# The loop over the five middle rounds of a four-layer graph network, written out on all engines

**Profile.** How to read it: one execution, slowest core, us unless ns; L and a number is a source line. 1 busy time by engine, 2 the same in 40 slices (tenths; PEclk the granted TensorE clock), 3 DMA queues, 4 the chain that set the end, 5 groups by cost and what they waited for, 6 DMA issues and landing times. The chain is left out here.

```text
span 1511.2 us, 46310 instructions
## 1 busy us (share of the span) xinstructions
PE 1386.5 (92%) x18300; PEld 1163.5 (77%) x18300; DVE 1263.0 (84%) x2677; ACT 1127.7 (75%) x1410; POOL 583.2 (39%) x758
## 2 busy tenths in 40 slices
PE   7899999999999989999899998999899998987673
PEld 4566978788787978879787887879688796877673
DVE  3447889998899889998799987999789988897697
ACT  5467769885897859985698857978599867975292
POOL 1221342525253541544325252445425535261314
PEclk9899999999999999999999999999999999997886
DMA  3203033120613125040431206122160403201050
GB/s 127 74 1 120 27 91 93 56 87 6 168 30 101 42 59 144 2 140 7 105 94 57 86 6 156 43 73 70 39 164 1 141 7 85 43 29 57 5 127 16
DMA packets 53804, 105.01 MB, mean 69 GB/s; under 512 B 15569, under 2 KB 32082, under 8 KB 52562
## 3 DMA queue, kind: packets, MB, share of 16 engines
q1 hardware_dynamic: 53586, 101.93, 24.4%
HBM read 37.95 MB, written 4.19 MB: 28 GB/s over the span
## 5 line engine op out<-in xcount | busy, mean ns | idle before, releaser
L959 ACT ACTIVATE arena<-Q,kbig 128x1024 fp8e4<-128x1024 f32 x480 | 513.6, 1138 | 50.1 <-PE op L2618 45.9
L2502 PE MATMUL sp<-xT,aT 128*128 128x512 f32 x512 | 253.6, 619 | 22.7 <-DVE nmax L1471 14.1
L1682 DVE TENSOR_TENSOR arena<-arena,mask 128x768 int32<-128x768 int32 (+1 forms) x288 | 258.3, 910 | 4.9 <-ACT arena L959 4.4
L646 POOL TENSOR_TENSOR MVf<-MVf,RSf 128x136 f32<-128x136 f32 (+1 forms) x80 | 71.2, 890 | 406.2 <-DVE MVf L1644 367.8
L1471 DVE CUSTOM_DVE_ANT_0 arena<-sp,arena 128x1024 f32<-128x1024 f32 x128 | 156.1, 1220 | 85.6 <-ACT arena L879 83.0
L2592 PE MATMUL pj<-PCf,mask 128*128 128x136 bf16 (+1 forms) x3072 | 205.9, 228 | 12.2 <-issue 11.2
L603 POOL TENSOR_SCALAR vare<-mv 128x1 f32<-128x1 f32 x128 | 63.3, 494 | 395.2 <-DVE mv L1499 395.1
L2592 PEld LDWEIGHTS pj<-PCf,mask 128*128 128x128 fp8e4 x3072 | 199.5, 98 | 18.6 <-issue 15.9
L2613 PE MATMUL op<-PCf,arena 128*128 128x102 bf16 x4096 | 202.6, 210 | 9.6 <-DVE arena L1682 9.4
L1666 DVE TENSOR_SCALAR arena<-Q,kneg 128x1024 fp8e4<-128x1024 f32 x288 | 208.0, 779 | 2.0 <-PE op L2618 0.9
L2613 PEld LDWEIGHTS op<-PCf,arena 128*128 128x128 fp8e4 x4096 | 195.9, 98 | 13.1 <-issue 10.7
(11 more groups left out here) (134 smaller groups left out, 2014.8 us busy)
## 6 DMA issues: line engine op xcount, KB each, us to landing
Q<-QR SPq DMA_DIRECT2D x96, 512.0 KB, 6.4
adj_in<-in_adj_dram SPq DMA_DIRECT2D x64, 512.0 KB, 5.8
mask<-maskN SPq DMA_DIRECT2D x8, 1024.0 KB, 5.3
XA<-in_x_dram SPq DMA_DIRECT2D x8, 512.0 KB, 5.6
out_dram<-y_out SPq DMA_DIRECT2D x7, 512.0 KB, 8.2
mask<-maskN SPq DMA_DIRECT2D x8, 128.0 KB, 3.7
out_dram<-y_out SPq DMA_DIRECT2D x2, 256.0 KB, 2.3
att<-in_L_gnn_a_dram SPq DMA_DIRECT2D x16, 0.1 KB, 1.6
```

What stands on the lines that cost most here:

```text
L959: act.activation(G[:, h % 2, j, :], Q[n % NQ][:, :], ACT.Relu, scale=STEEP, bias=kbig[:, j, h:h + 1], saturate=False).then_inc(s.relu_done, 1)
L1682: dve.tensor_tensor(G_bits[:, h % 2, words], G_bits[:, h % 2, words], mask_bits[:, words], ALU.bitwise_and).then_inc(s.g_ready, 1)
L2502: pe.matmul(SP[:, n * HALF:(n + 1) * HALF], aT[:, 128 * i:128 * i + 128], xT[:, n * HALF:(n + 1) * HALF], start=True, stop=False)
```

**Old kernel.**

| what | value |
|---|---|
| time, median of 3 runs | 1512.38 us (1511.54 to 1515.95) |
| the profiled execution | 1512.97 us, span 1511.2 us |
| PE (matmuls) busy | 1386.5 us, 92% |
| DVE busy | 1263.0 us, 84% |
| ACT busy | 1127.7 us, 75% |
| POOL busy | 583.2 us, 39% |
| executed instructions | 46310 |

**Task.**

```python
def attend_by_kind(x, adj, a):                  # layers 0 and 1, a has four rows
    e = leaky(einsum('kd,bid,bjd->kbij', a, x, x))
    alpha = where(adj == 1, e[0], -9e15)        # and kinds 2, 3, 4 in the same way
    return softmax(alpha, -1) @ x
def heads2(x, adj, W, b, att_src, att_dst):     # 4 heads
    xp = x @ W.T + b
    s = leaky(a_src[:, :, None, :] + a_dst[:, :, :, None])
    return softmax(s + where((adj > 0) | eye, 0, -inf)) @ xp
def heads3(x, adj, W, a):                       # 8 heads
    e = leaky(e_i[..., None] + e_j[..., None, :]) * exp(-0.1 * (max(adj) - adj))
    return elu(softmax(where(adj == 0, -inf, e)) @ h)
x = layernorm(x + attend_by_kind(x, adj, L0_a))
x = layernorm(x + attend_by_kind(x, adj, L1_a))
x = layernorm(x + heads2(x, adj, ...))
x = layernorm(x + heads3(x, adj, ...))
```

**Change tried.** In the programs of all five engines, the hardware loop becomes a loop of the language that builds the program, so that the five passes stand in it one behind the other. The numbers of graphs are then constants, in addresses and in waits. The same line is changed in each of the five programs.

```diff
             opening((0, 0), (1, 1))
             together((2, 2), (1, 1), (0, 0))
-            with sp.Fori(1, B - 2) as g:
+            for g in range(1, B - 2):
                 together((g + 2, g + 2), (g + 1, g + 1), (g, g))
             closing((6, 6), (7, 7))
...
-            with pool.Fori(1, B - 2) as g:
+            for g in range(1, B - 2):
...
-            with act.Fori(1, B - 2) as g:
+            for g in range(1, B - 2):
...
-            with dve.Fori(1, B - 2) as g:
+            for g in range(1, B - 2):
...
-            with pe.Fori(1, B - 2) as g:
+            for g in range(1, B - 2):
```

**After the run.** The edit saved 0.96% of the run time.

The written-out kernel took 1499.62 us (median of 6 runs, 1498.93 to 1501.48) beside 1514.16 us for the kernel before on the same chip (1509.19 to 1520.53). The ratio is 0.9904, with a 95% interval of 0.9879 to 0.9929: 10.7 to 18.3 us are gone. The profiled execution took 1501.48 us, the slowest of its six, with a span of 1498.4 us; that of before took 1512.97 with a span of 1511.2. So the two executions are 11.5 us apart in time and 12.8 us in their spans. The difference lies outside the spans: the written-out kernel's runs take 3.1 to 3.5 us more than their spans, the profiled one of before 1.8 us.

The account below looks back on a forecast made before the run. The prediction took PE's program to set the pace, with other engines in step through semaphores. Four jumps (14.4 us) plus register work (about 1 us) were to go, giving 1497.5 us, range 1492 to 1504.

Parts of the forecast that it names:

- The length of a round with and without a jump: PE's middle rounds: 177.4 us each after a jump back, 173.7 and 173.9 us without; 3.6 us more per jump.
- All five engines jump, so no queue catches up: At the seam between rounds all five engines jump back, so no other queue makes up PE's loss; no separate size.
- The lower clock after the pause: Sixteen PE matmuls take 3.45 us behind the last jump, 2.05 us behind the loop's exit; a lower clock was inferred.
- The size, four times 3.6 us: Writing out the loop's four jumps back saves 4 x 3.6 = 14.4 us, on the path.
- Registers, 0.2 us a round: Five passes without register work add a saving of about 5 x 0.2 = 1 us, within the noise of rounds.
- Fetched again on every pass: With 2.59 MB of instructions fetched, 56 bytes per executed one, the loop seems fetched again each pass; only program text is added.
- Pauses in the straight part: Rival: longer programs fetched with 3.6 us pauses per half round, 36 us against 14.4 saved, 1534 us; slower had chance 0.02.

**Why the prediction was right, and where it was off.**

**The main cause.** The kernel went from 1514.16 to 1499.62 us because four jumps back are gone from every engine's program. A jump back to a start that lies a whole round away left PE without instructions for 1.9 to 2.8 us and DVE for 1.3 to 1.5, and behind three of the four PE ran at half clock for a while (granted clock 0.50 for 6.3 us behind the second). That the distance is the price was shown apart from the loop: two kernels that execute the same instructions, one with jumps over 8 and one over 1024 skipped instructions at each of the four seams, took 1495.59 and 1519.97 us; the kernel with the loop took 1512.86 beside them. The Trainium skill says the same in "Runtime: NRT & Kernel Launch", section "Instruction fetch mechanics": a taken branch whose target lies outside the two pages at hand has to wait for a DMA of the target's page. The pair agrees, with 24.4 us between near and far.

**The length of a round with and without a jump.** The prediction read from the trace that rounds after a jump take 177.4 us and the others 173.8, and blamed the jump. That holds: with one jump back of four left, and registers in four of five rounds, the kernel took 1499.58 us, and only the round with the jump was longer than its neighbours, 175.7 beside 174.1 us. Its span was 1.5 us longer than that of the kernel without a jump (medians 1497.8 and 1496.3 us).

**All five engines jump, so no queue catches up.** This was argued from the program, and two runs showed it for PE against the rest. With PE alone written out the kernel took 1508.23 us beside 1513.54, because PE then waited up to 2.9 us for DVE, which paused for 1.3 to 1.5 us itself. With all but PE written out there was no gain (ratio 1.0021, 0.999 to 1.0051). Of the other four, only DVE's pause can be seen behind the loop's jumps; ACT paused (2.72 us) only in the kernel that jumps over 1024 instructions, and what SP and POOL add was not separated.

**The lower clock after the pause.** The prediction inferred it from sixteen matmuls of 3.45 us; the granted clock of the 6.3 us behind another jump of that trace is 0.50, 1.2 instead of 2.4 GHz. It makes most of the difference between a jump of 1.6 us (clock at 1.00 throughout) and one of 3.5 to 4.9 us: PE was busy 1.3 to 2.5 us longer with the same matmuls. Not every pause brought it: behind the first jump (idle 0.71 and 1.20 us), and behind one of the far jumps over 1024 instructions (idle 2.08 us), the clock stayed at 1.00. What decides it is open.

**The size, four times 3.6 us.** This term was too large for the two profiled executions, of which the one after was the slowest of its six: the four passes gave back 10.8 us, not 14.4. It took for granted that every written-out round is as short as the two straight ones before, 173.8 us; the four took 698.8 us, 174.7 each. In the second pass, for one, PE waited 1.70 us for a tile of XB from POOL; the rows stand below. In the kernel that jumps over 8 instructions at each seam the four passes took 695.5 us, 173.9 each, so nothing in a program without far jumps forbids that length. The medians moved by 14.5 us, as forecast, but their interval, 10.7 to 18.3 us, can't tell the two sizes apart. There is some luck in the match: the forecast had no term for time outside the span, and there the written-out kernel takes 3.1 to 3.5 us, the kernel before 1.8 (1.7 to 1.8 in 33 more runs of it). With PE alone written out it is 3.1 to 3.6 us, in the other kernels 1.7 to 2.1; the trace doesn't show what it is. With short jumps at the seams the kernel took 1495.59 us, less than without any, partly for this and partly for the shorter passes.

The wait in the second pass, timeline of PE and POOL in the written-out kernel:

```profile
567.11 0.33 PE L2477 MATMUL sp<-identf,XB 128*128 128x128 f32 x1 [1.70 <-POOL XB L613]
...
560.61 2.42 POOL L613 TENSOR_SCALAR XB<-Z,mv,rstd 128x128 f32<-128x128 f32 x1 [0.21 <-DVE mv L1499]
...
565.15 1.91 POOL L613 TENSOR_SCALAR XB<-Z,mv,rstd 128x128 f32<-128x128 f32 x1 [0.50 <-POOL rstd L605]
```

In the same pass before, one L613 took 0.80 us and the other 1.67. In the kernel that jumps over 8 instructions they took 0.81 and 1.67 us. What made POOL slower in this execution is open.

**Registers, 0.2 us a round.** The first pass took 173.90 us with registers and 173.68 without. In the kernel with one jump left, the rounds with registers and without a jump took 173.9 to 174.1 us; the same three rounds of the kernel that jumps over 8 instructions, without registers, took 173.7 to 173.8. The small term was of the right order, 0.2 to 0.5 us a round.

**Fetched again on every pass.** The prediction inferred this from 2.59 MB of fetched instructions. It read one of two queues, q8; the page has q14 beside it, with 60 packets and 0.49 MB. The inference holds: written out, q8 brings 146 packets and 2.39 MB, hardly less than the 158 packets with the loop. With PE alone written out q8 has 146 too, with PE alone in a loop 158: the twelve are PE's, three for each of its jumps. The DMA view shows a packet right behind the jump as well. These are its rows of instruction queues in 3 us behind the first jump, for the kernel before (556 to 559 us), for PE alone written out (555 to 558) and for PE alone in a loop (555 to 558):

```profile
q8 instruction: 1, 0.02, 2.5%
q14 instruction: 1, 0.01, 1.1%
...
q14 instruction: 1, 0.01, 1.2%
...
q8 instruction: 1, 0.02, 2.6%
```

The other three jumps show the same packets in all three kernels. At the same seam of the written-out kernel (553.5 to 556.5 us) there is none. So PE fetches on q8 where it pauses, and q14 fetches where DVE pauses.

**Pauses in the straight part.** The prediction named fetches with pauses in a longer straight program as its strongest danger. They didn't come: without jumps PE's rounds took 173.7 to 175.5 us.

**What to carry to other kernels.**

Where a trace holds rounds with and without a loop's jump, the ends of rounds on the busiest engine price the jump before anything is changed. The jump itself and the registers were cheap; what cost was a target far away, on PE and DVE at one seam, and the half clock of PE behind most of the pauses. Writing out one round and doubling the body of the loop took out three of the four jumps and brought the whole gain in time (1499.58 beside 1499.62 us), all but 1.5 us of it in the span, with a shorter program; writing out PE alone brought over a third of it (1508.23 beside 1513.54 us), and all but PE nothing.

**What the runs showed of the hardware that was not expected.**

In the kernel that jumps over 1024 skipped instructions at each of four seams, one seam cost 16.9 us and the other three 2.0 to 2.8 us each, pass by pass against the kernel that skips 8. At the first, PE stood still for 13.57 us, until 569.20. The DMA engines' busy tenths between 555 and 569.2 us of that execution, in 40 slices, and the transfers of data issued in it:

```profile
DMA  0000049989999998999988999999699992000000
...
Q<-QR SPq DMA_DIRECT2D x3, 512.0 KB, 7.2
out_dram<-y_out SPq DMA_DIRECT2D x1, 512.0 KB, 9.7
```

They are full from about 557 to 567 us with the loads of Q and the store of the graph behind, and PE goes on some 2 us after they empty. Instructions that have to be fetched late may have stood behind data there. That isn't shown: at the other three seams of this kernel the same transfers fill the DMA engines at the same point (from about 747.5, 923.5 and 1100 us), and PE stood still for 2.1 to 2.2 us only. The long wait was seen once; waits of this kind could also be what spreads the runs of this kernel from 1508.82 to 1525.01 us.
